# Cross-attention on one core: biases through TensorE, merged q/k and z steps, v on ScalarE, residual sum and variances on GpSimd

**Trace summary.** How to read it: one execution, slowest core, us unless ns; L and a number is a source line. 1 busy time by engine, 2 the same in 40 slices (tenths; PEclk the granted TensorE clock), 3 DMA queues, 4 the chain that set the end, 5 groups by cost and what they waited for, 6 DMA issues and landing times.

```text
span 2024.4 us, 37243 instructions
## 1 busy us (share of the span) xinstructions
PE 1876.3 (93%) x12842; PEld 1662.5 (82%) x12842; DVE 1188.9 (59%) x2494; ACT 688.0 (34%) x1317; POOL 359.6 (18%) x625
## 2 busy tenths in 40 slices
PE   3888788888489999999999999999999999999998
PEld 3777666667378899999999999999999999999998
DVE  3989899899467664544444444444444444444444
ACT  2667667666332222222222222222222222222222
POOL 4344444434300031100110111011001101100000
PEclk9999999999689999999999999999999999999999
DMA  4665665565100020010001001000100100000000
GB/s 90 86 92 82 90 88 81 86 88 68 58 4 0 1 84 1 0 41 1 0 0 42 1 0 42 1 1 0 42 1 0 42 1 1 0 0 12 21 21 32
DMA packets 80583, 65.80 MB, mean 33 GB/s; under 512 B 38664, under 2 KB 75632, under 8 KB 78448
## 3 DMA queue, kind: packets, MB, share of 16 engines
q1 hardware_dynamic: 80496, 64.66, 17.3%
HBM read 30.98 MB, written 8.39 MB: 19 GB/s over the span
## 4 chain that ended last, share of the span: by engine, by line
PE 70%; DVE 1%; ACT 0%; issue 0%; DVEq 0%; ACTq 0%
PE psum L1000 35%; PE psum L987 35%; DVE stage L943 0%; ACT h_raw L823 0%; PE psum L1027 0%; DVE h_hi L889 0%; PE psum L1047 0%; DVE h_lo L891 0%; DVE w_lo L863 0%; ACT w_hi L815 0%; DVE x L899 0%; PE psum L1037 0%; DVE bit L937 0%; DVE tried L939 0%; DVE accept L933 0%
## 5 line engine op out<-in xcount | busy, mean ns | idle before, releaser
L823 ACT ACTIVATE h_raw<-psum,b 128x512 f32<-128x512 f32 x512 | 351.9, 687 | 1084.7 <-PE psum L987 1082.4
L889 DVE CAST h_hi<-h_raw 128x512 fp32r<-128x512 f32 x512 | 223.8, 437 | 692.3 <-ACT h_raw L823 689.0
L1000 PE MATMUL psum<-w_hi,h_hi 128*128 128x256 f32 x2048 | 575.7, 281 | 1.6 <-DVE h_lo L891 1.5
L1000 PE MATMUL psum<-w_hi,h_lo 128*128 128x256 f32 x2048 | 575.0, 281 | 0.0
L1000 PE MATMUL psum<-w_lo,h_hi 128*128 128x256 f32 x2048 | 574.6, 281 | 0.0
L987 PE MATMUL psum<-x2T_hi,w_hi 128*128 (+1 forms) x1024 | 409.3, 400 | 4.9 <-DVE w_lo L863 4.9
L1000 PEld LDWEIGHTS psum<-w_lo,h_hi 128*128 128x128 f32 x2048 | 390.7, 191 | 19.1
L1000 PEld LDWEIGHTS psum<-w_hi,h_hi 128*128 128x128 f32 x2048 | 384.4, 188 | 25.6 <-DVE h_lo L891 3.2
L987 PE MATMUL psum<-x2T_lo,w_hi 128*128 (+1 forms) x1024 | 405.1, 396 | 0.0
L987 PE MATMUL psum<-x2T_hi,w_lo 128*128 (+1 forms) x1024 | 399.0, 390 | 0.0
L1000 PEld LDWEIGHTS psum<-w_hi,h_lo 128*128 128x128 f32 x2048 | 384.5, 188 | 0.0
(11 more groups left out here) (140 smaller groups left out, 1463.1 us busy)
## 6 DMA issues: line engine op xcount, KB each, us to landing
q_stk<-q_hi SPq DMA_DIRECT2D x64, 128.0 KB, 4.2
k_stk<-k_hi SPq DMA_DIRECT2D x64, 128.0 KB, 4.9
stage<-in_w1T SPq DMA_DIRECT2D x8, 1024.0 KB, 5.0
stage<-in_w2T SPq DMA_DIRECT2D x8, 1024.0 KB, 7.0
x<-in_x SPq DMA_DIRECT2D x16, 256.0 KB, 2.8
ctx_raw<-in_ctxT SPq DMA_DIRECT2D x16, 256.0 KB, 3.5
k_stk<-k_lo SPq DMA_DIRECT2D x32, 128.0 KB, 5.0
q_stk<-q_lo SPq DMA_DIRECT2D x32, 128.0 KB, 5.5
```

The lines of the kernel that those rows point to most:

```text
L823: act.activation(h_raw[j % 2][:], h_bank[j % HB], ACT.Gelu_apprx_tanh, bias=b1_now[s][:, j:j + 1]).then_inc(gelu_done, 1)
L889: dve.tensor_copy(h_hi[j % HN][:], h_raw[j % 2][:]).then_inc(h_hi_done, 1)
L1000: last = pe.matmul(y_bank[y][:, c, :], a[j % HN][:, tok], m[s][:, j, :], start=(j == 0 and i == 0 and c % 2 == 0), stop=(j == JC - 1 and i ...
```

**Old kernel.**

| | before |
|---|---|
| median of 3 runs | 2025.99 us (2025.23 to 2027.46) |
| the profiled execution | 2026.18 us |
| its span in the profile | 2024.4 us |
| TensorE busy (matmuls) | 1876.3 us, 93% |
| VectorE busy | 1188.9 us, 59% |
| ScalarE busy | 688.0 us, 34% |
| GpSimd busy | 359.6 us, 18% |
| first and last exponential of the attention | 42.2 and 522.1 us |

**Computes.**

```python
# attention; encoded = ctx, decoded = _layernorm(x)
q, k, v = decoded @ Wq.T + bq, encoded @ Wk.T + bk, encoded @ Wv.T + bv
# split in 16 heads of 16
attn = softmax(einsum('bhqd,bhkd->bhqk', q, k), axis=-1)
z = einsum('bhqk,bhkd->bhqd', attn, v).reshape(B, Sq, D)
y = z + decoded
x = x + (y - mean(y)) * rsqrt(var(y) + 1e-5) * gamma + beta
# experts, on u = _layernorm(x)
logits = einsum('bld,ed->ble', u, gate_weight)
gates = logits * (logits >= kth smallest of all logits)
h = gelu(einsum('bld,ehd->bleh', u, w1) + b1)
x = x + einsum('blde,ble->bld', einsum('bleh,edh->blde', h, w2) + b2, gates)
```

**Patch.** The biases of q, k and v are no longer added by ScalarE and VectorE on the way out of PSUM, but by one more matmul for each output: `qk_bias` holds the biases in rows, split in high and low parts, and `pick` selects the rows. The high parts of q and k lie in one tile and are written by one ScalarE instruction, the low parts by one VectorE instruction; the stacking takes five DMAs for each half instead of six. The copy of v moves from VectorE to ScalarE. The floor of 1e-30 under the sum of z becomes a bias on the copy of z^T, and the product of z is one instruction. GpSimd takes the sum of z and the residual, and computes the variances from the raw statistics itself, with a power instead of three Newton steps; the inverse roots are computed in two calls, and `v_pos` shares its memory with `xres`. The diff, cut to its core (the preparation of the biases at the start is left out but for its ends):

```diff
-STACK_DMAS = 6
+STACK_DMAS = 5
...
+    v_pos = xres
...
+    ROOT_STEPS, STATS_READ = 9, 3
+
...
-            for dst, row, src in ((q_stk, 0, q_hi), (k_stk, 0, k_hi), (q_stk, 1, q_hi), (k_stk, 1, k_lo), (q_stk, 2, q_lo), (k_stk, 2, k_hi)):
-                sp.dma_start(dst[h][row * DH:(row + 1) * DH, :, :].bitcast(F32),
-                             src[:].bitcast(F32)).then_inc(stacked[h], 16)
+            sp.dma_start(qk_stk[h][0:DH, :, :, :].bitcast(F32), qk_hi[:].bitcast(F32)).then_inc(stacked[h], 16)
+            for row, i, src in ((1, 0, qk_hi), (1, 1, qk_lo), (2, 0, qk_lo), (2, 1, qk_hi)):
+                sp.dma_start(qk_stk[h][row * DH:(row + 1) * DH, :, i, :].bitcast(F32),
+                             src[:, i, :].bitcast(F32)).then_inc(stacked[h], 16)
...
-                wait(sp, mv_done, b + 2)
+                wait(sp, in_root_done, ROOT_STEPS * (b - 1 - FIRST) + STATS_READ)
...
-        def roots(b, live):
-
-            first = ROOT_STEPS * (b - FIRST)
+        def roots(norms, root_done, call, x_tiles=None):
+
+            first = ROOT_STEPS * call
 
             def after(k):
                 pool.wait_ge(root_done, first + k)
                 alone(pool, pool_passed)
 
-            wait(pool, mv_done, b - FIRST + 1)
+            pool.tensor_tensor(spread[:, norms], stats[:, norms, :, 1], stats[:, norms, :, 4], ALU.subtract).then_inc(root_done, 1)
+            pool.tensor_tensor(total[:, norms], stats[:, norms, :, 1], stats[:, norms, :, 4], ALU.add).then_inc(root_done, 1)
+            pool.tensor_tensor(squares[:, norms], stats[:, norms, :, 2], stats[:, norms, :, 5], ALU.add).then_inc(root_done, 1)
+            after(1)
+            pool.tensor_tensor(spread2[:, norms], spread[:, norms], spread[:, norms], ALU.mult).then_inc(root_done, 1)
+            after(2)
+            pool.tensor_scalar(neg_total[:, norms], total[:, norms], -1.0, None, ALU.mult).then_inc(root_done, 1)
+            after(3)
+            pool.tensor_scalar(scaled[:, norms], squares[:, norms], 4.0 / D, 4.0 * EPS, ALU.mult, ALU.add).then_inc(root_done, 1)
+            after(6)
+            pool.tensor_tensor(ve[:, norms], scaled[:, norms], spread2[:, norms], ALU.add).then_inc(root_done, 1)
+            after(7)
+            pool.tensor_tensor(half_root[:, norms], ve[:, norms], power[:, norms], ALU.pow).then_inc(root_done, 1)
+            after(8)
+            if x_tiles is not None:
+                pool.tensor_tensor(rstd_x[:, x_tiles], half_root[:, X_IN, :], half_root[:, X_IN, :], ALU.add)
+                pool.tensor_tensor(shift_x[:, x_tiles], neg_total[:, X_IN, :], half_root[:, X_IN, :], ALU.mult)
+            pool.tensor_tensor(rstd[:, norms], half_root[:, norms], half_root[:, norms], ALU.add)
+            pool.tensor_tensor(shift[:, norms], neg_total[:, norms], half_root[:, norms], ALU.mult).then_inc(root_done, 1)
+
+        def in_roots(b, live):
+            wait(pool, xhat2_ready, b - 2)
+            wait(pool, xhat_ready, cap(b + 2, B))
+            wait(pool, in_stat_done, in_stats_by(b))
             alone(pool, pool_passed)
...
+            roots(slice(FFN_IN, X_IN + 1), in_root_done, b - FIRST, col((b + 2) * TB, TB) if live(2) else None)
+
+        def after_roots(p):
+            wait(pool, u_ready, p)
+            wait(pool, after_stat_done, p + 1)
+            alone(pool, pool_passed)
+            roots(slice(AFTER, AFTER + 1), after_root_done, p)
+
+        def add_residual(p):
+            wait(pool, xres_ready, p + 1)
+            wait(pool, t_loaded, 16 * TB * (p + 1))
+            alone(pool, pool_passed)
+            pool.tensor_tensor(t[:], t[:], xres[:], ALU.add).then_inc(t_ready, 1)
...
-            if live(2) or live(-1) or live(-2):
-                wait(pool, u_ready, b - 1)
-                wait(pool, xhat2_ready, b - 2)
-                wait(pool, xhat_ready, cap(n2, B))
-                roots(b, live)
+            if live(-1):
+                add_residual(b - 1)
+            if live(2) or live(-2):
+                in_roots(b, live)
+            if live(-1):
+                after_roots(b - 1)
...
-                pool.tensor_scalar(v_raw[:], v_raw[:], 0.0, None, ALU.min).then_inc(v_pos_done, 1)
+                pool.tensor_scalar(v_raw[:], v_raw[:], 0.0, -INF, ALU.min, ALU.max).then_inc(v_pos_done, 1)
...
-            act.activation(q_hi[:], turn[:, 0, :], ACT.Identity, bias=bq[:, h:h + 1])
-            act.activation(k_hi[:], turn[:, 1, :], ACT.Identity, bias=bk[:, h:h + 1]).then_inc(qk_hi_ready, 1)
+            act.activation(qk_hi[:], turn, ACT.Copy).then_inc(qk_hi_ready, 1)
+
+        def keep_v(n):
+            wait(act, v_full, n + 1)
+            wait(act, v_ready, n)
+            act.activation(v_raw[:], turn, ACT.Copy).then_inc(v_raw_ready, 1)
 
         def copy_z(b, h):
             wait(act, pv_full, 2 * (2 * b + h) + 2)
             wait(act, z_full, 2 * b + h)
-            act.activation(zT[:], pv, ACT.Copy).then_inc(zT_ready, 1)
+            act.activation(zT[:], pv, ACT.Identity, bias=tiny[:, 0:1]).then_inc(zT_ready, 1)
 
         def residual(p):
 
             wait(act, t_ready, p)
+            wait(act, v_ready, cap(p + 2, B))
...
+                    if at == (1, 0) and live(1):
+                        keep_v(n)
...
                     if at == (1, 4) and live(-2):
-                        wait(act, root_done, roots_done)
+                        wait(act, in_root_done, ROOT_STEPS * (b - FIRST + 1))
                         wait(act, x2T_full, p2)
                         alone(act, act_passed)
                         normalise(xhat2, lambda i: tile_of(x1, p2, i), FFN_IN, xhat2_ready)
-                    if at == (1, 5) and live(-1):
-                        wait(act, root_done, roots_done)
+                    if at == (1, 6) and live(-1):
+                        wait(act, after_root_done, ROOT_STEPS * b)
                         wait(act, x1_ready, p)
                         normalise(u, lambda i: t[:, i, :], AFTER, u_ready)
-                    if at == (1, 6) and live(2):
-                        wait(act, root_done, roots_done)
+                    if at == (1, 5) and live(2):
+                        wait(act, in_root_done, ROOT_STEPS * (b - FIRST + 1))
                         wait(act, xT_full, n2)
                         alone(act, act_passed)
                         normalise(xhat, lambda i: tile_of(x1, n2, i), X_IN, xhat_ready)
...
+        split = {side: b_parts[:, side, :, :] for side in (0, 1)}
...
+        dve.wait_ge(bias_turned, 1)
+        dve.tensor_copy(qk_bias[:], back[0:4 * KC, 0, 0:P]).then_inc(bias_set, 1)
...
         def qk_low(n, h):
 
             wait(dve, qk_hi_ready, 2 * n + h + 1)
-            dve.scalar_tensor_tensor(q_lo[:], turn[:, 0, :], bq[:, h:h + 1], q_hi[:].bitcast(F32), ALU.add, ALU.subtract)
-            dve.scalar_tensor_tensor(k_lo[:], turn[:, 1, :], bk[:, h:h + 1], k_hi[:].bitcast(F32), ALU.add, ALU.subtract)\
-               .then_inc(qk_lo_ready, 1)
+            dve.tensor_tensor(qk_lo[:], turn, qk_hi[:].bitcast(F32), ALU.subtract).then_inc(qk_lo_ready, 1)
 
         def norm_z(b, h):
 
             unit = 2 * b + h
             wait(dve, z_full, unit + 1)
             zz = back.rearrange("p c (h v) -> p c h v", v=VP)
-            dve.tensor_scalar(z_sum[:], zz[:, :, :, DH], 1e-30, None, ALU.max).then_inc(z_sum_done, 1)
-            wait(dve, z_sum_done, unit + 1)
-            dve.reciprocal(z_inv[:], z_sum[:]).then_inc(z_inv_done, 1)
+            dve.reciprocal(z_inv[:], zz[:, :, :, DH]).then_inc(z_inv_done, 1)
             wait(dve, z_inv_done, unit + 1)
             wait(dve, z_stored[h], 16 * b)
-            for c in range(TB):
-                last = dve.tensor_tensor(z[h][:, :, c, :], zz[:, c, :, 0:DH], z_inv[:, c, :].unsqueeze(2).to_broadcast([P, UH, DH]), ALU.mult)
-            last.then_inc(z_ready, 1)
-
-        def statistics(b, norm, src):
-            wait(dve, mv_done, b - FIRST)
+            dve.tensor_tensor(z[h][:].rearrange("p h c d -> p c h d"), zz[:, :, :, 0:DH],
+                              z_inv[:].unsqueeze(3).to_broadcast([P, TB, UH, DH]), ALU.mult).then_inc(z_ready, 1)
+
+        def statistics(norm, src, done):
             for i in range(TB):
                 last = dve.bn_stats(stats[:, norm, i, :], src(i))
-            last.then_inc(stat_done, 1)
-
-        def add_residual(p):
-            wait(dve, xres_ready, p + 1)
-            wait(dve, t_loaded, 16 * TB * (p + 1))
-            dve.tensor_tensor(t[:], t[:], xres[:], ALU.add).then_inc(t_ready, 1)
-
-        def means(b, live):
-
-            wait(dve, stat_done, stats_by(b))
-            wait(dve, root_done, ROOT_STEPS * (b - FIRST))
-            alone(dve, dve_passed)
-            for k, norm in ((-1, AFTER), (-2, FFN_IN), (2, X_IN)):
-                if live(k):
-                    for i in range(TB):
-                        last = dve.bn_aggr(mv[:, norm, i, :], stats[:, norm, i, :])
-            last.then_inc(mv_done, 1)
-
```

(124 more changed lines are left out.)

4 lines of the change are left out of this document (removed).

**Forecast.** The prediction took VectorE to pace the attention, with the experts untouched. A gain of 1.6 us a batch over 16 batches, some 26 us, less about 2 us for bias preparation, gave 2001 us, range 1984 to 2016.

**Effect.**

| | before | after |
|---|---|---|
| median | 2025.98 us (2025.23 to 2027.46, 4 runs) | 2004.26 us (2002.05 to 2009.05, 4 runs) |
| the profiled execution | 2026.18 us | 2002.05 us |
| its span | 2024.4 us | 2000.3 us |
| TensorE busy | 1876.3 us | 1897.0 us |
| VectorE busy | 1188.9 us | 1152.6 us |

A forecast was written before the change was run, and what follows sets the result against it.

The forecast's parts named there:

- VectorE sets the pace before: Attention stage: VectorE is the pacing engine, busy 92.18 us of a 100 us stretch, against 81.16 for TensorE.
- 3.0 us of VectorE work a batch, of which 1.6 us arrives: Attention batches: VectorE loses 3.0 us each, 48 us over 16; expected gain 1.6 us each, some 26 us.
- Six more matmuls at most 0.28 us each: TensorE, each attention batch: six more 256-column matmuls, at most 0.28 us each, with TensorE already at 81%.
- The stacking DMAs take some of the gain: Between q/k halves: ScalarE's 2 us a batch wait for stacking DMAs should grow and take some gain.
- GpSimd has room: Attention stage: GpSimd is half idle, with room for the residual sum and the second root call.
- its longer chain: GpSimd, waiting twice a batch for VectorE's statistics, delays next v and residual over 1 us: about 2040 us; slower 0.08.
- 2 us for preparing the biases at the start: Kernel start: preparing the biases costs about 2 us, taken off the gain of some 26 us.

**Why the prediction was right in its total, though not in all its terms.**

The forecast was 2001 us, the time 2004.26 us. The main cause of the 21.7 us is that VectorE has less to do in each batch, 25.4 us instead of 27.9, together with six small bias matmuls that keep TensorE's clock up.

15.4 us of the gain lie in the 13 full batches (397.2 to 381.8 us), and there neither part is enough. With the bias matmuls left out of the kernel after, the 13 batches took 404.2 us, more than before. With six matmuls of the same form, of zeros, added to the kernel before, they took 397.2 us, as before. With 3.6 us of VectorE work a batch added to the kernel after, 47 us in 13 batches, they took 403.8 us, 22.0 us more; by that price, 0.47 us for each us of work, the 2.5 us taken off come to some 15 us, an estimate.

The gain shows in two ways: a batch at full clock fell from 29.7 to 29.2 us, and the time that the 13 batches spend above that length fell from 11.4 to 2.2 us, because TensorE's clock falls to half in fewer of them. Another 7.3 us were gained at the end of the attention, of which 4.4 us behind the last exponential: there the other engines wait for GpSimd's inverse roots, and with a power instead of Newton steps a call takes 3.2 us instead of 5.7.

- **VectorE sets the pace before: right for the batches at full clock.** With a tile for each half's q and k parts, and so without ScalarE's wait for the stacking DMAs, the kernel before still has batches of 29.7 us at full clock (2021.08 us in all, of 2025.85). With 2.7 us of TensorE work a batch added they grew by only 0.5 us.
- **3.0 us of VectorE work a batch, of which 1.6 us arrives: right in direction, too large in both sizes.** VectorE's busy time fell by 2.5 us a batch, from 27.9 to 25.4; 0.25 us of the forecast's 3.0 was idle time. A batch at full clock became 0.5 us shorter, and an average one 1.2 us, the rest of it by the clock, which the forecast did not count.
- **Six more matmuls at most 0.28 us each: mis-sized.** They take few rows (8 and 2) and stand among matmuls of 128 rows. A projection takes 2.3 us with two of them and 1.4 us without, counted to the start of the next matmul. Where the stacking DMAs were not waited for, a batch with them took 28.42 us and one without them 25.58: 2.8 us a batch, 0.47 us each. The busy mean of a 128-row neighbour (278 ns) was no upper bound. The Trainium skill, in "TensorEngine Tiling (Array Packing)", section "Key Properties", says that changing the tiling mode drains TensorE; that would fit the gaps around these matmuls, though no run here changes the rows alone. In "TensorE: Matmul & The Clock Gate", section "Why this matters for your kernels", the Trainium skill gives a single matmul of 32 rows the same time as one of 128. No run here has one by itself; among 128-row matmuls those of 8 rows have a busy mean of 372 ns against 278, and the measured 0.47 us against a spacing of 0.12 us decides.
- **The stacking DMAs take some of the gain: right.** ScalarE's wait for them grew from 2.0 to 2.5 us a batch; with a tile for each half it was gone and the kernel took 1989.89 us, 14.4 us less, 0.8 us a batch.
- **GpSimd has room: right as far as the trace shows.** It was busy for 53.69 of 100 us, and between 60 and 480 us no engine waits for its residual sum or its roots. The forecast feared its longer chain; behind the last exponential the chain of one call was shorter, and this gave about 4.4 us that no term of the forecast held.
- **2 us for preparing the biases at the start: not seen.** The first exponential begins at 41.4 us instead of 42.2. The terms of the forecast add up to 2002 us, not 2001.
- **The clock was left out: the step that was missing.** The forecast read a stretch of 100 us for its busy times and passed over its granted clock of 0.96. Most of what the 13 batches gained (9.2 of 15.4 us) is time above the full-clock length. The added matmuls have a part in it: leaving them out of the kernel after made it 10 us slower (2014.19 us), with a TensorE pause of 3.6 us in one batch, clocks of 0.89 to 0.95 in every batch, and ScalarE standing 4.7 us a batch for a DMA. Matmuls of the same form, of zeros, added to the kernel before cost 3 to 5 us in all (2032.02 us) for some 2.7 us of TensorE work a batch, and the batches with a low clock went from 11 to 4 of 13.

That the total came out near was luck in part. The forecast gave the 13 batches 1.6 us each, 20.8 us, and they gave 15.4, in which a clock gain that was not counted made up for a full-clock batch that shortened by 0.5 us only. It gave the start and the end of the attention some 3 us, and they gave 10.0; the experts took back 1.3.

The runs show pauses and low clocks together; that the pause, and not the smaller busy share that goes with it, brings the clock down was not separated. How the gain of the 13 batches divides between VectorE's shorter work and the filling by matmuls stays open, as with ScalarE's wait for the stacking DMAs in place each gained nothing there without the other. The removed work was never given back alone in its own places and size, so what v on ScalarE, the merged steps and the five DMAs brought one by one is not known either.

**What to carry to other kernels.**

Where a software pipeline shows a granted clock below 1.00, list its periods one by one with their clocks before summing busy times: those at full clock tell the bound, the rest what pauses cost. A run that puts work back has to be read for how much it really put back: here 3.6 us a batch for an intended 3.0, against 2.5 removed. A matmul of a few rows is not priced by its neighbours; measure its place start to start. Look for the cross-engine wait that stops TensorE: with ScalarE's wait for the stacking DMAs gone, leaving the small matmuls out turned from a loss of 10 us into a gain of 48 us.

**What the runs showed of the hardware.**

- In pauses of TensorE of 3 us in all, two pieces of 1.9 and 1.1 us with one group of transposes between them, the granted clock went to the 1.2 GHz level (0.70, then 0.50); four transposes took 1.05 instead of 0.66 us there. Pauses of 0.79 and 1.04 us in the kernel after were followed by it too, and pauses of 0.54 and 1.05 us were not.
- Taking matmuls out made a kernel slower: 2014.19 against 2004.26 us, at granted clocks of 0.89 to 0.95.
- A float32r matmul of 8 or 2 rows and 256 columns among 128-row ones cost 0.47 us of the batch, where 128-row ones follow each other at 0.12 us.
- An addition of 128x512 elements on VectorE took 0.68 us at four places of a batch and 1.58 us at the fifth; no run shows why.
- GpSimd's power took 0.72 us on 128x2 and 1.04 us on 128x4 elements, against 0.2 us for its other small steps; its minimum of v on 128x512 took 0.61 us when a second operation, a maximum with minus infinity, was added to it, and 1.49 us without.
